# Squares of g added on GpSimd, summed on TensorE once per batch

### What is the reference?

```python
def _hgrn_forward(x, Wi, Wf, Wg, g_norm_weight, Wo):
    i = jnp.einsum('bld,ed->ble', x, Wi)
    f = jnp.einsum('bld,ed->ble', x, Wf)
    gate = jax.nn.sigmoid(f)
    i_in = jax.nn.silu(i) * (1.0 - gate)
    _, o = jax.lax.associative_scan(combine, (gate, i_in), axis=1)
    g = jnp.einsum('bld,ed->ble', x, Wg)
    rms = jax.lax.rsqrt(jnp.mean(jnp.square(g), axis=-1, keepdims=True) + EPS)
    out = g * rms * g_norm_weight * (o * jax.nn.sigmoid(o))
    return jnp.einsum('ble,de->bld', out, Wo)
x = x + _hgrn_forward(_layernorm(x, axis=-1), ...)
```

### What does the change do?

`add_squares` on GpSimd adds the squares of units 1 to 3 of a batch to those of unit 0, which ScalarE writes straight to the new tile `gacc`; TensorE's `square_sums` reads `gacc` once per batch, at the place where the sums of the last unit stood. The groups between i and g inside a batch are gone. GpSimd's two powers, `root1` and `root_ms`, keep their content and are placed among the additions.

```diff
--- before.py
+++ after.py
@@ -112,6 +112,7 @@
     wscale = at(d, "scale_of_matrix", [P, 2 * E3], f32)
     undo = at(d, "undo", [P, 2], f32)
     b1t = at(d, "fc1_bias_tile", [P, E3 * D // P], f32)
+    gacc = at(d, "g_squares_summed", [P, SEQ], f32)
 
 
 
@@ -216,7 +217,7 @@
         t_done = sem("t_done"); xT_hi = sem("xT_hi"); xT_lo = sem("xT_lo")
         f_done = sem("f_done"); i_done = sem("i_done"); g_done = sem("g_done"); ss_done = sem("ss_done")
         gate_done = sem("gate_done"); keep_done = sem("keep_done"); sigi_done = sem("sigi_done")
-        gsq_done = sem("gsq_done"); sigo_done = sem("sigo_done")
+        gsq_done = sem("gsq_done"); gsq_added = sem("gsq_added"); sigo_done = sem("sigo_done")
         isig_done = sem("isig_done"); inp_done = sem("inp_done"); state_done = sem("state_done")
         go_done = sem("go_done"); mixed_done = sem("mixed_done"); oT_hi = sem("oT_hi"); oT_lo = sem("oT_lo")
         ms_done = sem("ms_done"); rms_done = sem("rms_done"); y_done = sem("y_done"); x1_done = sem("x1_done")
@@ -409,13 +410,21 @@
                 pool.wait_ge(ms_done, b + 1)
                 pool.tensor_tensor(rms[:, :], ms[:, :], minus_half[:, :], ALU.pow).then_inc(rms_done, 1)
 
+            def add_squares(b, last):
+
+                for e in range(1, C):
+                    pool.wait_ge(gsq_done, C * b + e + 1)
+                    wait(pool, gsq_added, (C - 1) * b + e - 1)
+                    pool.tensor_tensor(gacc[:, :], gacc[:, :], gsq[:, :], ALU.add).then_inc(gsq_added, 1)
+                    if e == 1 and not last:
+                        root1(b + 1)
+                root_ms(b)
+
             root1(0)
-            root1(1)
+            add_squares(0, False)
             with pool.Fori(1, BATCH - 1) as b:
-                root_ms(b - 1)
-                root1(b + 1)
-            root_ms(BATCH - 2)
-            root_ms(BATCH - 1)
+                add_squares(b, False)
+            add_squares(BATCH - 1, True)
 
 
             def waited():
@@ -570,11 +579,11 @@
                                  (xT[:, 0, c, :], xT[:, 1, c, :]), c, c == C - 1)
                 return last
 
-            def square_sums(u, e):
-                pe.wait_ge(gsq_done, u + 1)
+            def square_sums(b):
+                pe.wait_ge(gsq_added, (C - 1) * (b + 1))
                 for t in range(TB):
-                    last = pe.matmul(ps_ss[:, t:t + 1], gsq[:, t * P:(t + 1) * P], ones[:, :],
-                                     start=(e == 0 and t == 0), stop=(e == C - 1), skip_group_check=True)
+                    last = pe.matmul(ps_ss[:, t:t + 1], gacc[:, t * P:(t + 1) * P], ones[:, :],
+                                     start=(t == 0), stop=True, skip_group_check=True)
                 last.then_inc(ss_done, 1)
 
             def units(b):
@@ -591,8 +600,6 @@
                         pe.wait_ge(raw_lo, 2)
                     wait(pe, isig_done, u)
                     project(ps_i, 1, e).then_inc(i_done, 1)
-                    if e > 0:
-                        square_sums(u - 1, e - 1)
                     if first(b) and e == 0:
                         pe.wait_ge(raw_lo, 3)
                     wait(pe, gsq_done, u)
@@ -644,7 +651,7 @@
                 turn_x(b, 1)
 
                 out_chunks(b - 1, 0, range(C - 1))
-                square_sums(C * b - 1, C - 1)
+                square_sums(b - 1)
                 out_chunks(b - 1, 0, (C - 1,))
                 turn_x(b, 2)
                 pe.wait_ge(row2_done, 1)
@@ -672,7 +679,7 @@
                 units(b)
             out_chunks(BATCH - 1, 0, range(C - 1))
             out_chunks(BATCH - 1, 1, range(C - 1))
-            square_sums(C * BATCH - 1, C - 1)
+            square_sums(BATCH - 1)
             out_chunks(BATCH - 1, 0, (C - 1,))
             out_chunks(BATCH - 1, 1, (C - 1,))
             for t in (2, 3):
@@ -864,8 +871,12 @@
                     act.wait_ge(mixed_done, u + 1)
                     wait(act, y_done, TB * b)
                     act.activation(oT[:, 0, e, :], mixed[:, :], ACT.Copy).then_inc(oT_hi, 1)
-                    wait(act, ss_done, u)
-                    act.activation(gsq[:, :], ps_g[:, :], ACT.Square).then_inc(gsq_done, 1)
+                    if e == 0:
+                        wait(act, ss_done, b)
+                        act.activation(gacc[:, :], ps_g[:, :], ACT.Square).then_inc(gsq_done, 1)
+                    else:
+                        wait(act, gsq_added, (C - 1) * b + e - 1)
+                        act.activation(gsq[:, :], ps_g[:, :], ACT.Square).then_inc(gsq_done, 1)
                     if isinstance(b, int) and u in MEASURES and MEASURES[u][1] is not None:
                         measure(MEASURES[u][1])
 
@@ -1080,7 +1091,7 @@
                             norm(b + 1)
 
             def mean_square(b):
-                dve.wait_ge(ss_done, C * (b + 1))
+                dve.wait_ge(ss_done, b + 1)
                 dve.tensor_scalar(ms[:, :], ps_ss[:, 0:TB], 1.0 / D, EPS, ALU.mult, ALU.add).then_inc(ms_done, 1)
 
             def residual(b, t):
```

### Where does the old version spend its time?

How to read it: one execution, slowest core, us unless ns; L and a number is a source line. 1 busy time by engine, 2 the same in 40 slices (tenths; PEclk the granted TensorE clock), 3 DMA queues, 4 the chain that set the end, 5 groups by cost and what they waited for, 6 DMA issues and landing times.

```text
span 738.1 us, 11515 instructions
## 1 busy us (share of the span) xinstructions
PE 620.2 (84%) x3103; PEld 433.3 (59%) x3104; DVE 441.1 (60%) x761; ACT 277.8 (38%) x403; POOL 252.9 (34%) x338
## 2 busy tenths in 40 slices
PE   2998999999993899888889702499999999999981
PEld 2777877888882677676778601255545545545540
DVE  6885466574554466777777299555555555555550
ACT  4554774542430235455444540322222222222220
POOL 1000000000002156557556462334444444444431
PEclk9999999999997899999999855699999999999997
DMA  8495982303113224555544480234444445554432
GB/s 300 147 339 178 388 287 94 133 0 118 52 58 99 72 87 152 181 179 170 212 159 143 143 334 22 57 56 77 82 82 80 84 82 85 85 85 85 84 59 28
DMA packets 42841, 95.27 MB, mean 129 GB/s; under 512 B 4416, under 2 KB 4416, under 8 KB 42560
## 3 DMA queue, kind: packets, MB, share of 16 engines
q0 software_dynamic: 13296, 35.40, 22.1%
q1 hardware_dynamic: 23184, 46.98, 18.4%
q10 hardware_dynamic: 6336, 12.58, 4.7%
HBM read 69.78 MB, written 25.17 MB: 129 GB/s over the span
## 4 chain that ended last, share of the span: by engine, by line
PE 51%; DVE 11%; issue 10%; POOL 9%; ACT 7%; DMA 4%; ACTq 1%; POOLq 0%; DVEq 0%
PE bank L561 15%; PE bank L562 14%; PE bank L563 14%; PE bank L701 5%; ACT attn_raw L832 3%; POOL x_rows L435 2%; POOL out_rows L456 2%; DMA out_rows<-y_rows,rows_to_scatter 2%; POOL rstd L446 2%; DMA out_rows<-x_rows,rows_to_scatter 1%; POOL x_rows_dram L463 1%; PE bank L576 1%; DMA x_rows<-x_rows_dram,rows_to_gather 1%; PE bank L723 1%; DVE scan_state L1057 1%
## 5 line engine op out<-in xcount | busy, mean ns | idle before, releaser
L528 POOL DMA_INDIRECT out_rows<-y_rows,rows_to_scatter x39 | 62.4, 1600 | 112.8 <-DVE y_rows L1460 84.0
L561 PE MATMUL bank<-x_norm_T,attn_w 128*128 128x512 f32 x192 | 77.7, 405 | 2.2 <-issue 2.2
L563 PE MATMUL bank<-x_norm_T,attn_w 128*128 128x512 f32 x192 | 76.0, 396 | 0.0
L562 PE MATMUL bank<-x_norm_T,attn_w 128*128 128x512 f32 x192 | 75.9, 395 | 0.0
L980 ACT ACTIVATE hidden<-hidden_pre 128x512 f32<-128x512 f32 x39 | 24.5, 629 | 112.6 <-DVE hidden_pre L1449 112.6
L561 PE MATMUL bank<-expert_w,hidden_T 128*128 x156 | 59.4, 381 | 5.5 <-issue 2.8
L561 PE MATMUL bank<-expert_w,x_T 128*128 x156 | 59.9, 384 | 2.3 <-DVE x_T L1437 2.3
L562 PE MATMUL bank<-expert_w,x_T 128*128 x156 | 59.9, 384 | 0.0
L563 PE MATMUL bank<-expert_w,x_T 128*128 x156 | 59.7, 383 | 0.0
L562 PE MATMUL bank<-expert_w,hidden_T 128*128 x156 | 59.1, 379 | 0.0
L563 PE MATMUL bank<-expert_w,hidden_T 128*128 x156 | 59.1, 379 | 0.0
(11 more groups left out here) (225 smaller groups left out, 1473.2 us busy)
## 6 DMA issues: line engine op xcount, KB each, us to landing
attn_raw<-in_expert_w ACTq DMA_DIRECT2D x12, 1024.0 KB, 8.9
ctx_stage<-in_expert_w SPq DMA_DIRECT2D x8, 1024.0 KB, 5.3
raw_even<-in_expert_w SPq DMA_DIRECT2D x6, 1024.0 KB, 5.4
ctx_stage<-in_ctxT SPq DMA_DIRECT2D x4, 1024.0 KB, 5.3
attn_raw<-in_expert_w SPq DMA_DIRECT2D x4, 1024.0 KB, 8.9
x_residual<-in_x SPq DMA_DIRECT2D x4, 1024.0 KB, 7.7
x_rows_dram<-x_residual SPq DMA_DIRECT2D x16, 256.0 KB, 2.2
fc_bias_rows<-in_fc_b SPq DMA_DIRECT2D x2, 2048.0 KB, 12.0
```

Of the source, the lines that this page charges most:

```text
L528: pool.indirect_dma_start(out=out, out_offset=bass.IndirectOffsetOnAxis(ap=idx_out[:, k:k + 1], axis=0), in_=yb[:, k % 2, :], in_offset=No ...
L561: pe.matmul(dst, lhs_lo, rhs[0], start=(n == 0), stop=False)
L562: pe.matmul(dst, lhs_hi, rhs[0], start=False, stop=False)
L563: return pe.matmul(dst, lhs_hi, rhs[1], start=False, stop=last)
```

### What were the times without the change?

| | before |
|---|---|
| time, median of 3 | 736.53 us |
| span of the profiled execution | 738.1 us |
| PE busy in the span | 620.2 us (84%) |
| DVE busy | 441.1 us (60%) |
| ACT busy | 277.8 us (38%) |
| POOL busy | 252.9 us (34%) |
| GpSimd's `pow` on the mean square, L410, x4 | 1007 ns each |

### Faster or slower?

Change in run time: +1.2%.

| | before | after |
|---|---|---|
| median of the runs | 738.33 us (735.99 to 740.61, 4 runs) | 748.95 us (743.32 to 755.32, 4 runs) |
| ratio after to before | | 1.012, 95% interval 1.0068 to 1.0171 |
| span of the profiled execution | 738.1 us | 749.1 us |
| GpSimd's power of the bounds (ends the attention part) starts at | 230.3 us | 237.6 us |
| the four mean squares are read at | 65.7, 118.7, 169.8, 220.1 us | 67.0, 124.0, 175.8, 227.4 us |

A forecast was written before the change was run, and what follows sets the result against it. TensorE's matmuls were taken to bound batches 2 and 3, ScalarE's weight squaring batches 0 and 1. The terms -4.7 - 0.5 + 2.4 + 0.6 gave -2.2 us, so 734.3 us, range 731.3 to 738.3 us.

The forecast's parts named there:

- Six groups in batches 2 and 3 are on the path, 4.7 us, and 0.5 us for the rest: Inside the batches: removing six square-sum groups of 0.79 us in batches 2 and 3 saves 4.7 us, six others 0.5.
- The addition takes 1.0 us, with handovers 1.2 us: At batch ends, between squaring and sums: GpSimd's addition of 512 elements a partition takes about 1.0 us, 1.2 with two handovers.
- Two batch ends pay it in full, 2.4 us, and the last one 0.6 us: Ends of batches 1 and 2 pay the whole addition, 2.4 us; batch 3, where TensorE arrives late, perhaps half, 0.6 us.
- The end of batch 0 hides behind ScalarE's weight squares: At the end of batch 0 the addition costs nothing, being hidden behind ScalarE's squaring of expert weights.
- The additions of the middle chunks are not waited for: Inside the batches: GpSimd's additions for middle chunks cause no wait, since a chunk takes 9.1 us; no cost counted.
- The strongest rival of the prediction: At batch ends: addition takes twice 1.0 us and slows VectorE; three ends pay 2.5 us each, about 739 us.

### Why was the prediction wrong?

The prediction was 734.3 us, a gain of 2.2 us: -4.7 and -0.5 for the sums that go, +2.4 and +0.6 for the addition at the batch ends. Measured was a ratio of 1.012 (1.0068 to 1.0171), a median of 748.95 us (of all four runs) beside 738.33.

**Main cause.** At the first three batch ends TensorE now stands idle for 3.4 to 4.0 us at a stretch until GpSimd has added the last squares, and at the fourth for 1.3 us (12.6 us in all; before, its idle time at the batch ends was 3.0 us in all). Behind these stretches its granted clock stands at 0.50, that is 1.2 GHz instead of 2.4, for 17.0 us in sum where it had been 6.8 us. The number that shows it: the changed kernel with 15 matmuls of no use put into each of the first three waits, all else equal, was at 1.0013 (0.9978 to 1.0048) of the time before, not 1.012. The other test agrees: with the last chunk's squares handed to TensorE without an addition it was 1.0038 (1.0000 to 1.0076). An estimate from the two profiled executions: 9.6 us more idle time at the ends and 10.2 us more at half clock, which is 5.1 us of work lost, against 9.5 us of sums saved, leave 5.2 of the 7.3 us by which the attention part grew; the other 2.1 us are not assigned. The filling takes away what the clock cost and not the wait; the filled kernel is still 1.0% behind the one with the sums left out and nothing added (0.9914), and how that splits between the wait and VectorE was not measured.

**"Six groups in batches 2 and 3 are on the path, 4.7 us, and 0.5 us for the rest": right.** With the twelve groups left out and no addition at all, so that the mean square lacks three chunks of four, the kernel took 734.7 us, 0.9914 of before, 6.4 us less (4.0 to 8.7) where the prediction had 5.2, and the attention part ended 4.9 us earlier. Batches 2 and 3 were 3.5 and 2.7 us shorter, batch 1 not at all.

**"The addition takes 1.0 us, with handovers 1.2 us": nearly right.** It took 1.29 us, and with the handovers the sums start 1.4 to 1.5 us after the square.

**"Two batch ends pay it in full, 2.4 us, and the last one 0.6 us": this step failed.** It priced a wait of TensorE by the duration of what it waits for. Two things are missing. First, the time saved inside the batches makes TensorE arrive earlier and becomes part of the same wait: the removal alone already raised the idle time at the first three ends from 1.8, 1.1 and 0.1 us to 3.2, 2.0 and 1.1 us; with the additions it is 3.9, 4.0 and 3.4. Second, the clock behind the wait was put at nothing in the sum. It was to be read in the chain of waits of the kernel before, where matmuls took 0.43 us behind the idle stretches at the ends of batches 0 and 1, and 0.23 us at the end of batch 2, where TensorE had hardly been idle:

```profile
66.92 0.43 PE bank L561
121.28 0.43 PE bank L561
171.27 0.23 PE bank L562
```

**"The end of batch 0 hides behind ScalarE's weight squares": wrong.** TensorE was idle for 3.9 us there instead of 1.8 and then at half clock for 6.8 us instead of 3.4, its next transposes came later, and ScalarE's first weight squares behind it started at 74.13 us instead of 71.59.

**"The additions of the middle chunks are not waited for": right, and not enough.** TensorE does not wait for them, but they hold up VectorE: the normalisation operation that meets one takes 1.58 us instead of 0.54. With the additions run beside the old kernel and their sum unused, it took 743.5 us, a ratio of 1.0066 (1.0033 to 1.0099). The strongest rival of the prediction, 739 us, had the addition take twice 1.0 us and VectorE slowed down at the batch end; the addition took 1.29 us, and the only work of VectorE that was longer there was a small routing operation at the end of batch 0 (1.03 us instead of 0.24). In the changed kernel, adding the third chunk only after the normalisation took the hold-up away and left the ratio at 1.0114, so how much of the loss in the changed kernel is this hold-up is not settled; the two intervals leave room for nearly 6 us either way.

**The parts do not add up, and that is the lesson of the sum.** The removal alone was at 0.9914, one addition at each batch end with TensorE waiting for it at 1.0020, the additions run beside at 1.0066: multiplied, that is 1.000. The change has all three and is at 1.012. The remainder of 1.2% is more than the error of these ratios (by the four intervals together about 0.8%). It appears in the two kernels in which early arrival and late release meet in a long stretch, the changed one and the one with an addition put off, and filling that stretch takes 1.07% back. That the remainder is the clock behind the longer stretch is argued from these sizes; what is shown is that the kernel with the stretch filled is back near the time before.

Everywhere in these traces the granted clock is 0.50 or 1.00, with mixed values only in windows that hold an edge. The page "TensorE: Matmul & The Clock Gate" of the Trainium skill, section "What's actually happening", says that the gated state is the default and activity releases it, with two levels only. The traces agree on the levels.

### What carries over to other kernels?

A wait of the bounding engine is not priced by what it waits for alone. Take the whole idle stretch, with the time that the same change frees ahead of it, and look in the trace how the matmuls behind idle stretches of that length run; if they run at 0.43 us instead of 0.23, the stretch costs its own length and more. When work moves from a busy TensorE to another engine, keep the last piece off the handover (here: let TensorE sum the last chunk itself, which brought the ratio from 1.012 to 1.0038 and so made no faster kernel than the one before), and see first whether the lighter half of the change, the removal, gains enough to pay for the rest.

### What did the runs show of the hardware?

- The fall of the clock can come behind the idle stretch: at the end of batch 2 of the changed kernel it reads 1.00 through the idle windows from 170 to 174 us and falls at 174.6 us, once TensorE works again. It need not: in the kernel before it fell at 65.1 us, inside the idle stretch from 63.9 to 65.8 us.
- Six idle stretches of 3.1 to 4.1 us, in the changed kernel and in the one with an addition put off, were each followed by 3.4 or 6.8 us at half. Shorter ones did not always give the same: 1.1 us was followed by 3.4 us (before, end of batch 1), 1.3 us by nothing in the changed kernel and by 6.8 us in the one with an addition put off, and 2.0 us by nothing with the removal alone where 2.2 us was followed by 3.4 us with the additions run beside.
- A GpSimd addition of two f32 tiles (128x512) took 1.29 us, with one tile read twice 1.06 us. It held one of VectorE's f32 `tensor_scalar` operations from SBUF to SBUF from 0.54 to 1.58 us, about 1.04 us more, while operations that read PSUM kept their 0.69 us. "SBUF — State Buffer", section "Who interferes with whom", of the Trainium skill says that VectorE's `tensor_scalar` can take the port pair that it shares with GpSimd, that whoever comes first has it for the whole instruction, and that the other is blocked. The trace agrees with its 1.58 us beside the 1.29 us of the addition.
- In another stretch of the changed kernel a VectorE `tensor_tensor` of 152 elements, 317 ns long before, lasted 8928 ns while GpSimd worked through two additions of 4.1 us each. It is recorded as begun 0.65 us ahead of the first of them and ended 0.2 us behind the second, so here a start ahead of GpSimd's additions did not spare it the wait for both; no run here shows why:

```profile
433.77 8.93 DVE L1365 TENSOR_TENSOR expert_number_if_real<-iota_row,reductions 128x152 f32<-128x152 f32 x1
...
434.42 4.08 POOL L509 TENSOR_TENSOR expert_w<-ctx_stage,expert_w 128x2048 f16<-128x2048 f32 x1
...
438.45 4.06 POOL L509 TENSOR_TENSOR expert_w<-raw,expert_w 128x2048 f16<-128x2048 f32 x1
```
